# TensorE's turn of a software-pipelined two-layer kernel begins with another step: the transpose of layer 0's second normalisation in place of `down 6`

**Trace summary.** One profiled execution on the slowest core, in us unless ns is written; L12 is line 12 of the kernel. 1 busy time (PEld: TensorE's weight loads), 2 busy tenths in 40 slices (PEclk: granted clock), 3 DMA queues, 4 the chain that ended last, 5 costly groups with the idle time before them and its releaser, 6 DMA issues. The chain is left out here.

```text
span 1685.8 us, 38083 instructions
## 1 busy us (share of the span) xinstructions
PE 1401.8 (83%) x11601; PEld 1119.7 (66%) x11601; DVE 1168.5 (69%) x2655; ACT 839.5 (50%) x1690; POOL 785.2 (47%) x1324
## 2 busy tenths in 40 slices
PE   2446877789998999899999799979999989884786
PEld 1333544557786877677777677767878777674776
DVE  5567796778787879597878587768888784541232
ACT  1333546464747474547475565637474636261121
POOL 1000142616464655446464547363646463646443
PEclk9777898879999999899999899989999999896897
DMA  6223132356566656466666484836666566572675
GB/s 210 84 94 106 38 116 75 113 188 200 169 214 167 221 168 209 134 190 188 201 186 204 147 247 130 258 104 188 205 174 213 159 219 199 176 216 99 204 226 170
DMA packets 205080, 287.07 MB, mean 170 GB/s; under 512 B 36544, under 2 KB 167872, under 8 KB 200800
## 3 DMA queue, kind: packets, MB, share of 16 engines
q1 hardware_dynamic: 172048, 246.82, 45.0%
q0 software_dynamic: 25824, 27.35, 7.6%
q10 hardware_dynamic: 7088, 11.29, 1.9%
HBM read 211.06 MB, written 66.72 MB: 165 GB/s over the span
## 5 line engine op out<-in xcount | busy, mean ns | idle before, releaser
L944 POOL DMA_INDIRECT out_x<-ys,blk x134 | 242.1, 1807 | 297.9 <-DMA out_x<-ys,blk 127.4
L1822 PE MATMUL bank<-xs_hi,wring 128*128 128x256 f32 x804 | 262.4, 326 | 7.0 <-issue 2.5
L1839 PE MATMUL y_ps<-wring,h 128*128 128x128 f32 (+1 forms) x1608 | 239.6, 292 | 26.7 <-issue 26.6
L1527 DVE TENSOR_TENSOR h<-tt,bank 128x512 f32<-128x512 f32 x168 | 114.7, 684 | 186.7 <-PE bank L1824 155.3
L1839 PEld LDWEIGHTS y_ps<-wring,h 128*128 128x128 f32 (+1 forms) x1608 | 210.4, 199 | 50.1 <-issue 40.9
L1458 DVE TENSOR_REDUCE mneg<-bank 128x2 f32<-128x512 f32 (+1 forms) x384 | 236.5, 682 | 9.8 <-PE bank L1705 8.9
L1823 PE MATMUL bank<-xs_hi,wring 128*128 128x256 f32 x804 | 230.8, 287 | 0.0
L1824 PE MATMUL bank<-xs_lo,wring 128*128 128x256 f32 x804 | 230.4, 287 | 0.0
L1131 ACT ACTIVATE arena<-bank 128x512 f32<-128x512 f32 x384 | 197.7, 609 | 26.4 <-PE bank L1753 17.6
L1180 ACT ACTIVATE tt<-bank 128x512 f32<-128x512 f32 x168 | 97.1, 595 | 159.2 <-PE bank L1824 142.5
L1822 PEld LDWEIGHTS bank<-xs_hi,wring 128*128 128x128 f32 x804 | 157.4, 196 | 21.6 <-issue 12.1
(11 more groups left out here) (258 smaller groups left out, 3044.2 us busy)
## 6 DMA issues: line engine op xcount, KB each, us to landing
wring<-w_all SPq DMA_DIRECT2D x201, 640.0 KB, 7.2
blk<-queue SPq DMA_DIRECT2D x67, 272.0 KB, 3.0
q_stack<-q_rows SPq DMA_DIRECT2D x16, 1024.0 KB, 6.9
k_stack<-k_rows SPq DMA_DIRECT2D x16, 1024.0 KB, 9.2
rows<-mod_rows SPq DMA_DIRECT2D x32, 384.0 KB, 4.2
q_rows<-qk_halves SPq DMA_DIRECT2D x48, 256.0 KB
k_rows<-qk_halves SPq DMA_DIRECT2D x48, 256.0 KB
w_all<-wring ACTq DMA_DIRECT2D x4, 1536.0 KB, 6.8
```

What stands on the lines that cost most here:

```text
L944: send(g.indirect_dma_start(acc, bass.IndirectOffsetOnAxis(ap=blk[:, b, t, IDCOL:IDCOL + 1].bitcast(I32), axis=0), ys[:, b % 2, t, :], Non ...
L1527: frees(v.tensor_tensor(h32[:, u % 3], tt[:, u % 2, :], ps.bank(f"eu{u}")[:], ALU.mult), f"eu{u}")
L1822: mm(dst[:, at], w_hi[:, w], xs_hi[:, b % 2, :], start=True, stop=False)
L1839: last = mm(y_ps[:, at:at + P], h32[rows_, u % 3, SLOTS * c + P * t:SLOTS * c + P * (t + 1)], wd[rows_, n, P * c:P * (c + 1)], start=j == ...
```

**Starting point.**

| | us |
|---|---|
| median of three timed runs | 1698.23 |
| the three runs | 1696.80, 1704.15, 1698.23 |
| the profiled execution | 1687.54 |
| its span, first to last instruction | 1685.8 |
| TensorE busy with matmuls in the span | 1401.8 |
| VectorE busy | 1168.5 |
| ScalarE busy | 839.5 |
| GpSimd busy | 785.2 |

**Task.**

```python
h = _layernorm(x) * (1 + ca) + sa
x = x + ga * _L0_attn_ref(h, ...)      # one head of 128
h = _layernorm(x) * (1 + cb) + sb
x = x + gb * _L0_ffn_ref(h, ...)       # operands rounded to blocks of FP4
...                                    # the modulation of layer 1
h = _layernorm(x) * (1 + ca) + sa
x = x + ga * _L1_attn_ref(h, ...)      # 16 heads of 8, causal
h = _layernorm(x) * (1 + cb) + sb
x = x + gb * _L1_ffn_ref(h, ...)       # mixture of experts: 2 of 4 used experts a token
```

**Patch.** The head of `pe_order`, 24 steps from `down 6` to `down 11`, goes to its end, each with a lead that is one more: what a turn did first for pair n is now done last in the turn before. The uses of `USES` are turned over in the same way. The orders of the other four engines are not touched.

```diff
-USES = [(0, "eg9", "A", 1, 1, 9), (4, "O", "D", 3, 4, 1), (0, "eu9", "D", 0, 0, 4), (0, "eg10", "A", 5, 0, 1),
...
-        (4, "T2", "A", 5, 4, 1), (3, "LK", "D", 2, 3, 2), (2, "OT1", "D", 4, 2, 3), (4, "G0", "A", 3, 4, 2),
+USES = [(4, "T2", "A", 5, 4, 1), (3, "LK", "D", 2, 3, 2), (2, "OT1", "D", 4, 2, 3), (4, "G0", "A", 3, 4, 2),
...
-        (1, "eu8", "D", 3, 0, 3), (5, "PT1", "A", 4, 5, 7)]
+        (1, "eu8", "D", 3, 0, 3), (5, "PT1", "A", 4, 5, 7), (1, "eg9", "A", 1, 1, 9), (5, "O", "D", 3, 4, 1),
...
 def pe_order(do):
 
-    do(0, "down", 6), do(0, "gate", 9), do(4, "out0"), do(0, "up", 9), do(0, "gate", 10), do(3, "turn3"), do(2, "rows", 0)
-    do(0, "down", 7), do(0, "up", 10), do(0, "down", 8), do(2, "rows", 1), do(0, "up", 11), do(2, "rows", 2)
-    do(0, "down", 9), do(0, "gate", 11), do(2, "rows", 3), do(2, "weigh", 0), do(1, "lift", 0), do(2, "weigh", 1)
-    do(2, "turn_out", 0), do(2, "rows", 4), do(0, "down", 10), do(2, "rows", 5), do(3, "query1"), do(0, "down", 11)
     do(4, "turn2"), do(3, "key1"), do(2, "turn_out", 1), do(4, "gate0", 0), do(4, "up0", 0), do(4, "gate0", 1)
...
-    do(1, "up", 7), do(1, "gate", 8), do(5, "probs0", 0), do(1, "up", 8), do(5, "probs0", 1)
+    do(1, "up", 7), do(1, "gate", 8), do(5, "probs0", 0), do(1, "up", 8), do(5, "probs0", 1), do(1, "down", 6)
+    do(1, "gate", 9), do(5, "out0"), do(1, "up", 9), do(1, "gate", 10), do(4, "turn3"), do(3, "rows", 0), do(1, "down", 7)
+    do(1, "up", 10), do(1, "down", 8), do(3, "rows", 1), do(1, "up", 11), do(3, "rows", 2), do(1, "down", 9)
+    do(1, "gate", 11), do(3, "rows", 3), do(3, "weigh", 0), do(2, "lift", 0), do(3, "weigh", 1), do(3, "turn_out", 0)
+    do(3, "rows", 4), do(1, "down", 10), do(3, "rows", 5), do(4, "query1"), do(1, "down", 11)
```

**After the run.** Change in run time: -2.5%.

The changed kernel takes 1658.70 us, the median of four runs from 1657.31 to 1659.85; the kernel before took 1700.81 beside it. The ratio is 0.9753, 95% interval 0.9726 to 0.9780. A run more than 1.5% above the fastest of its kernel counts as slow and is left out of the ratios and ranges given here. The profiled execution took 1659.26 us, 28.3 less than the one of before (1687.54).

A forecast was written before the change was run, and what follows sets the result against it. TensorE was taken to set the pace of fast turns, with three slow branches back in its loop adding 25.3 us. The profiled 1687.54 less 25.3 gave 1662.2, forecast as 1662; range 1656 to 1680.

The forecast's parts named there:

- faster: Chance, 0.86, that the changed kernel beats the median of before by more than 0.5%, 8.5 us.
- The cause: TensorE's loop touches eight pieces of code and asks for a ninth; three of eight branches back are slow, costing 25.3 us.
- the signs to look for: TensorE's nine branches under 0.3 us, no "issue" at the loop's head, queue 8 about 49 packets, turns 85 to 90 us.
- No change: Rival at the loop's branch: busy DMA queues make it slow; three to five of eight stay slow, 1687 to 1704; chance 0.09.
- Slower: Rival at the loop's branch: a pending fetch makes it slow; all eight slow, 1729.5 us; chance 0.06.
- Partly: Rival: the race stays for the first branch or two, until the eighth piece is in; 1671 to 1679; chance 0.05.
- The race: At the loop's end: a branch is slow only if the ninth piece is asked for, 46 instructions ahead, before it comes.
- The term of 25.3 us: Cost of the loop's three slow turns: 95.10 + 93.20 + 93.80 - 3 x 85.60, slow clock included.
- the lower bound (1658): Forecast time if the loop's turn of 89.50 us also becomes a fast one, 3.9 us less.
- the same 8.4 us: Price of a slow branch at its new place, behind `down 11`, where no wait could hide it: 25.3 / 3.
- the 10.7 us: Gap between median and profiled run of before, read as runs with four or five slow branches; if something else, 1673.

The follow-up runs named there:

- 19: The kernel before with 19 semaphore increments that nobody waits for ahead of TensorE's loop: 1663.9 us, ratio 0.9815.
- 7: The kernel before with 7 semaphore increments that nobody waits for ahead of TensorE's loop: 1661.0 us, ratio 0.9814.
- 100: The kernel before with 100 semaphore increments that nobody waits for ahead of TensorE's loop: 1673.0 us.
- 237: The changed kernel with 237 semaphore increments that nobody waits for ahead of TensorE's loop: 1756.0 us, ratio 1.0348.
- 197: The changed kernel with 197 semaphore increments ahead of TensorE's loop, 47 instructions in its first piece, 8 in the eighth: 1707.5 us, ratio 1.0082.
- 6: The kernel before with 6 semaphore increments that nobody waits for ahead of TensorE's loop: 1725.8 us, ratio 1.0223.
- two longer loops: The kernel before with 72 more semaphore increments in the loop: eight pieces, 1723.6 us; with 19 ahead of the loop as well: seven pieces, 1675.7 us.
- Six instructions of tail: The kernel before with 216 semaphore increments ahead of TensorE's loop, 47 instructions in its first piece, 6 in the eighth: 1698.6 us, ratio 1.0044.
- the longer loop: The kernel before with 72 more semaphore increments in the loop, in eight pieces, 118 instructions in the eighth: 1723.6 us.
- the longer loop in seven pieces: The kernel before with 72 more semaphore increments in the loop and 19 ahead of it: 1675.7 us.

**Why the prediction held, and where it did not.**

1662 was forecast, 1656 to 1680, against 1658.7; faster was given 0.86.

**The cause was named.** Slow branches come from a loop that lies in eight pieces of code, one more than fits together with the piece asked for ahead; in seven pieces they vanish. The runs with 19, 7 and 100 instructions show it without moving a product, the runs with 237 and 197 bring the stalls back into the new order, and 6 against 7 puts the edge at the instruction that was counted. The packets of the two longer loops show the ninth piece coming in ahead of each branch and another being fetched again behind it. So the new order is fast only by where its code happens to begin. One rival is not separated by a run: every loop of eight pieces here also begins at most 47 instructions before the end of a piece, every loop of seven at least 163, so that a start close to an edge could matter by itself; a loop of eight pieces that begins further ahead was not tried. The packets speak for the count. Of the signs to look for, all came: 49 packets, branches under 0.3 us, no "issue" at the head, turns of 85.1 to 85.5 us.

**"No change", a branch that is slow because the queues are busy,** falls with the kernel with 19. **"Slower", a fetch that is pending,** falls with the changed kernel's own trace: a packet that comes in just behind the branch at 612.2 us, and a fast branch. Its eight slow branches did not come, nor did those of the Trainium skill's rule of two kept blocks (Runtime: NRT & Kernel Launch, Instruction fetch mechanics), which gave the same time: the trace of the changed kernel passes through seven pieces eight times, with that one packet behind the first branch and none after it. **"Partly"** did not come either, as no branch was slow.

**The race was wrong.** "In fast turns the branch came before the ninth was asked for" made the tail of the eighth piece decide. Six instructions of tail gave four slow branches of eight and eight instructions in the new order gave eight of eight. The sum did not need it, since seven pieces ask for no ninth; the rivals' times did. That the ninth piece takes the place of the first, which the prediction called its reading, is seen in the longer loop and fits every run here, but what decides, among loops of eight pieces, whether it is asked for in a pass is open: three slow of eight at a tail of 46, four at 6, six at 52, eight at 118, and eight at 8 and at 48 in the new order.

**The term of 25.3 us was short by 3.** The three slow turns are that term; the turn of 89.50 us with its clock of 0.94 became a fast one too, 3.9 us, which I kept for the lower bound (1658). The other turns gave 1.6 more, and the 2.5 outside the loop were lost. In the changed kernel's trace no turn of the loop has a clock under 1.00. In other runs of seven pieces it is 0.98 to 1.00 over the loop, so this part comes and goes.

**The price of a slow branch, "the same 8.4 us" at the new place,** was wrong both ways: 11.1 us there with 7 instructions in the first piece, (730.00 - 683.20) / 8 = 5.9 with 47. How soon a second piece is needed looks like one part of it: the stalls themselves come to 3.6 us a branch with 47 in place of 8.3 with 7, but the tail changed with them. How much is queued at the branch may be another: in the new place `down 11` and query1 keep TensorE busy for 2 us and more after its sequencer has come to the branch. No run takes the two apart.

**The median.** I read the 10.7 us between the profiled run of before and the median as one or two slow branches more. The timed runs leave no trace, so that is not shown. What is shown is the spread: the kernel before ran from 1677.0 to 1700.2 us on one chip, the changed kernel from 1664.7 to 1669.3 beside it.

**What to carry to other kernels.**

A loop whose code takes up nearly all the pieces that stay at hand, eight of 256 instructions on TensorE here, can cost 6 to 11 us in a pass, depending on where it begins, and any edit ahead of it moves that. Look for "issue" in front of the first instruction behind a branch, count the packets of the instruction queue in a pass, and try a few instructions that do nothing ahead of the loop before any order is judged faster or slower. Where two orders are compared, first see that both loops touch the same number of pieces.

**What I had not expected of the hardware.**

A lone semaphore increment costs TensorE's sequencer some 0.154 us when nothing else is queued: the kernel with 237 more starts its 238 from 11.0 to 47.5 us. The 0.126 us that I had worked out from the wait of 29.89 us is too low, since the first of them ran while TensorE still had matmuls to do. In the loop 72 of them a turn cost (695.7 - 686.6) / 8 = 1.1 us, by the eight turns of the longer loop in seven pieces and of the kernel with 19, in the same order and on the same chip:

```profile
L1590 PEldq EVENT_SEMAPHORE  x238: 51/51/51, 11.0 to 47.5; - x119
...
586.80:1282.50 695.70, 656.67 (x5690) 529.52 (x5690) 562.39 (x1281) 411.74 (x833) 383.36 (x625) 0.98 0.62 190
...
587.70:1274.30 686.60, 648.23 (x5690) 525.56 (x5690) 561.36 (x1280) 411.56 (x833) 383.17 (x626) 0.99 0.63 193
```
